# Cross attention and expert layer on eight cores: input halves a quad later, exponential ahead of the head scaling, routing band by transfers

### What is the reference?

```python
def _div_clamp_fp8(x, scale):
    y = jnp.clip(x / scale, -448.0, 448.0).astype(bfloat16)
    return y.astype(float8_e4m3fn).astype(float32)

def xattn(h, cond, ...):
    ln_out = _ln(h, ln_w, ln_b)
    q  = _ln(linear_fp8(ln_out, wq, q_in_scale), qln)      # 16 heads of 128
    k  = _ln(linear_fp8(ln_out, wk, k_in_scale), kln)      # 8 groups
    v  = linear_fp8(ln_out, wv, v_in_scale)
    core = gqa(q, k, v)                                    # softmax(q k / sqrt(128)) v
    qx = _ln(linear_fp8(ln_out, wqx, qx_in_scale), qxln)   # cross queries
    kx, vx = split(cond @ w_kv_x.T); kx = _ln(kx, kxln)
    xout = gqa(qx, kx, vx)
    catq = _div_clamp_fp8(concatenate([core, xout]), proj_smooth)
    return catq @ wproj.T * (proj_in_scale * proj_w_scale)

def ffn(h, ...):                                           # 8 experts of 176, top 2; shared 352
    scores = softmax(h @ gate_w.T); topk_w, topk_idx = top_k(scores, 2); topk_w /= topk_w.sum()
    y = sum over the 2 of topk_w * (silu(h @ w1[e]) * (h @ w3[e])) @ w2[e]
    return y + silu(h @ sw1) * (h @ sw3) @ sw2

x = x + xattn(_layernorm(x), ctx_2048, ...)
x = x + ffn(_layernorm(x), ...)
```

### Which lines change?

Three edits: the split of the cross queries' input in halves (`split_input` for TX, the operations of L763 and L771, two of each) moves from the end of quad 0 to the middle of quad 1, in the slots `yhi` and `ylo`. In quad 0 of tiles 0 and 1, where there is no routing, ScalarE takes the exponential and the evacuation of the values ahead of the head scaling, as it did in quads 1 to 3. And the band is made of zeros by VectorE's memset, into which ten transfers write rows of ones, in place of two selections by GpSimd.

```diff
+        ones_row = sb("ones_row", [NE, I], BF16)
...
+            sp.wait_ge(pad_zeroed, 4)
+            for e in range(NE):
+                sp.dma_start(expert_rows[e:e + 1, I * e:I * e + I], ones_row[e:e + 1, :]).then_inc(band_made, 16)
             residual(1)
-            sp.wait_ge(band_made, 1)
+            sp.wait_ge(band_made, 16 * NE)
             for q in range(1, 4):
                 sp.dma_start(expert_rows[32 * q:32 * q + 32, :], expert_rows[0:32, :]).then_inc(bands_copied, 16)
...
-            def expert_band():
-                rows = expert_rows[0:32, :]
-                pool.wait_ge(pad_zeroed, 3)
-                made(pool.affine_select(out=rows, in_=rows, compare_op=ALU.is_ge, fill=0.0, base=0,
-                                        pattern=[[1, 2 * NU * P]], channel_multiplier=-I))
-                pool.affine_select(out=rows, in_=rows, compare_op=ALU.is_ge, fill=0.0, base=I - 1,
-                                   pattern=[[-1, 2 * NU * P]], channel_multiplier=I).then_inc(band_made, 1)
...
-                if (t, j) == (0, 0):
-                    expert_band()
...
-                if j == 0:
+                routed = ffn(t - 2) and j == 0
+                if routed:
                     scale_cat(0)
                     scale_cat(1)
...
                     act.activation(ex[:, :, :], shifted[:, :, :], ACT.Exp, scale=SCALE).then_inc(exp_done, 1)
-                if j > 0:
+                if not routed:
                     tanh("mid")
                     evac_values()
                     scale_cat(0)
...
-                if j == 0:
+                if routed:
                     tanh("mid")
...
-                if j == 0:
+                if routed:
                     evac_values()
...
-                if j > 0:
+                if not routed:
                     scale_cat(1)
...
-            dve.memset(expert_rows[0:32, :], 1.0).then_inc(pad_zeroed, 1)
+            dve.memset(expert_rows[0:32, :], 0.0).then_inc(pad_zeroed, 1)
+            dve.memset(ones_row[:, :], 1.0).then_inc(pad_zeroed, 1)
...
-                    xhi, xlo = split_input(xx_step, t, (TX,))
...
                 yhi = ylo = nothing
+                if has(t) and j == 1:
+                    yhi, ylo = split_input(xx_step, t, (TX,))
                 if has(t) and has(t + 1) and j == 3:
                     yhi, ylo = split_input(xqkv_step, t + 1, (TQ, TK, TV))
...
                 xpull()
-                xhi()
-                xlo()
```

More of the change, by code:

```diff
@@ L873, in scaled_input @@
                     return last
-                xclip = xbinade = xmagic = xpush = xpull = xhi = xlo = nothing
+                xclip = xbinade = xmagic = xpush = xpull = nothing
                 def first_inputs():
@@ L921, in rank_before @@
                     if due:
-                        dve.wait_ge(const_step, 11)
+                        dve.wait_ge(const_step, 10)
                         dve.wait_ge(gate_step, by(17, t - 2, 7))
@@ L1287, in step @@
                     pe.wait_ge(s_up, 32)
-                    pe.wait_ge(const_step, 11)
-                    pe.wait_ge(pad_zeroed, 3)
+                    pe.wait_ge(const_step, 10)
+                    pe.wait_ge(pad_zeroed, 4)
                     pe.wait_ge(bands_copied, 48)
```

### What does the profiler show before the change?

One profiled execution on the slowest core, in us unless ns is written; L12 is line 12 of the kernel. 1 busy time (PEld: TensorE's weight loads), 2 busy tenths in 40 slices (PEclk: granted clock), 3 DMA queues, 4 the chain that ended last, 5 costly groups with the idle time before them and its releaser, 6 DMA issues.

```text
span 289.1 us, 6284 instructions; the slowest of 8 cores (286.9 to 289.1 us)
## 1 busy us (share of the span) xinstructions
PE 250.5 (87%) x2071; PEld 184.1 (64%) x2071; DVE 226.6 (78%) x737; ACT 171.4 (59%) x406; POOL 164.1 (57%) x335
## 2 busy tenths in 40 slices
PE   1276899868869987999999989998999979999996
PEld 1023554545535564768678766777776759998995
DVE  5977569998988899988687989997758787686441
ACT  2125488596668957693855767865729486521420
POOL 6529979489385946764838174927575371323141
PEclk9997599999979997999999999999999999999999
DMA  4999999970000130000000001000000000000000
GB/s 70 175 201 225 288 312 215 272 130 2 0 0 2 40 67 0 2 1 2 0 3 0 20 1 39 0 2 2 3 0 18 2 18 2 2 2 2 7 14 18
DMA packets 6576, 15.63 MB, mean 54 GB/s; under 512 B 1104, under 2 KB 3248, under 8 KB 6416
## 3 DMA queue, kind: packets, MB, share of 16 engines
q0 software_dynamic: 2304, 5.24, 11.6%
q1 hardware_dynamic: 4240, 9.98, 11.4%
HBM read 19.60 MB, written 0.52 MB: 70 GB/s over the span
## 4 chain that ended last, share of the span: by engine, by line
PE 53%; DVE 26%; ACT 10%; POOL 5%; issue 5%; DMA 1%; DVEq 0%; ACTq 0%; POOLq 0%
PE bank L1240 14%; PE bank L1193 7%; PE bank L1252 7%; PE bank L1202 6%; DVE stats L825 5%; PE bank L1321 5%; PE bank L1165 4%; PE bank L1214 4%; ACT qkT L560 3%; DVE rsum L1059 2%; ACT cat L598 2%; DVE xp L771 2%; PE bank L1365 2%; ACT raw L697 2%; PE bank L1123 2%
## 5 line engine op out<-in xcount | busy, mean ns | idle before, releaser
L1202 PE MATMUL bank<-w_attn,xp 128*128 128x512 f16 x192 | 54.9, 415 | 10.6 <-DVE xp L771 9.6
L1240 PE MATMUL bank<-xnT,w_up 128*128 128x128 f32 x448 | 55.3, 278 | 1.4 <-DVE gu L868 1.4
L465 POOL TENSOR_TENSOR act_ff<-gu,combs 128x256 f32<-128x256 f32 x28 | 21.2, 759 | 61.1 <-DVE gu L868 49.5
L1240 PEld LDWEIGHTS bank<-xnT,w_up 128*128 128x128 f32 x448 | 52.3, 192 | 3.2 <-DVE gu L868 2.2
L825 DVE BATCH_NORM_STATS2 stats<-raw 128x6 f32<-128x128 f32 x192 | 41.0, 277 | 3.5 <-ACT raw L568 3.2
L598 ACT ACTIVATE cat<-bank,inv_smooth 128x128 bf16<-128x128 f32 x128 | 35.7, 382 | 6.4 <-PE bank L1214 6.4
L1165 PEld LDWEIGHTS bank<-ident,raw 128*128 128x128 f32 x192 | 23.8, 147 | 24.5 <-DVE raw L835 8.4
L560 ACT ACTIVATE qkT<-bank,vec,ln_scale 128x512 f32<-128x512 f32 x48 | 37.9, 791 | 0.7 <-PE bank L1165 0.5
L1165 PE MATMUL bank<-ident,raw 128*128 128x128 f32 x192 | 31.0, 286 | 7.8 <-DVE raw L835 4.2
L1202 PEld LDWEIGHTS bank<-w_attn,xp 128*128 128x128 f16 x192 | 18.4, 104 | 28.9 <-issue 14.8
L568 ACT ACTIVATE raw<-bank 128x512 f32<-128x512 f32 x48 | 29.1, 606 | 12.7 <-PE bank L1202 10.4
(11 more groups left out here) (130 smaller groups left out, 451.7 us busy)
## 6 DMA issues: line engine op xcount, KB each, us to landing
w_attn<-in_w_blocks POOLq DMA_DIRECT2D x12, 256.0 KB, 11.4
w_kv<-in_kv_blocks SPq DMA_DIRECT2D x4, 512.0 KB, 10.0
w_proj<-in_proj_blocks POOLq DMA_DIRECT2D x4, 512.0 KB, 13.5
w_up<-in_w1T SPq DMA_DIRECT2D x1, 1760.0 KB, 15.9
w_up<-in_w3T SPq DMA_DIRECT2D x1, 1760.0 KB, 24.0
w_down<-in_w SPq DMA_DIRECT2D x1, 1664.0 KB, 28.4
xin<-in_x SPq DMA_DIRECT2D x4, 128.0 KB, 5.4
cin<-in_cond SPq DMA_DIRECT2D x4, 128.0 KB, 5.6
```

The source lines that it names most:

```text
L1202: last = nc.tensor.matmul(dst, xp[:, ty, part, c, :], w_attn[:, i, c, :], start=(c == 0 and part == 0), stop=(c == KC - 1 and part == 1))
L1240: last = nc.tensor.matmul(dst, w_up[:, w, c, at:at + P], xnT[:, fu % 2, c, :], start=(c == 0), stop=(c == KC - 1))
```

### What were the times without the change?

| what | us |
|---|---|
| median of 3 runs | 290.04 |
| profiled execution, its own time | 290.9 |
| its span, slowest core (core 0) | 289.1 |
| spans of the other cores | 286.9 to 287.7 |
| granted TensorE clock, core 0 and the others | 0.970; 0.982 to 1.000 |
| TensorE matmul busy | 250.5 (87%) |
| VectorE busy | 226.6 (78%) |
| ScalarE busy | 171.4 (59%) |
| GpSimd busy | 164.1 (57%) |
| share of the chain that ended last | PE 53%, DVE 26%, ACT 10%, POOL 5% |

### What was predicted before the run?

TensorE was taken to bound most of a quad of steps, VectorE each tile's first quad, where the edits act. Terms -1.9 - 0.6 + 0.65 = -1.85 us gave 288.2 us, range 286.6 to 289.7.

### Faster or slower?

Faster: a run takes 1.2% less time than it did.

The changed kernel takes 286.5 us (median of 4 runs, 286.43 to 287.2) against 290.04 us before: ratio 0.988, 95% interval 0.9861 to 0.9898. That is 3.5 us faster, where 1.85 us was forecast; the time lies just under the range, whose lower end was 286.6 us.

The account below looks back on a forecast made before the run.

Parts of the forecast that it names:

- tile 1: First quad: exponential put first ends the row sum's 0.83 us wait, input halves leave VectorE's string; about 1.9 us gained.
- the loss of 0.65 us in tile 0's second quad: Low halves come straight before the normalisation, said to be on the chain; about 0.65 us lost.
- the band as zero: Two GpSimd operations of 1.67 us leave a stretch off the chain, transfers have some 60 us; counted zero, memset too.
- tiles 2 and 3: Halves leave the first quads, TensorE nearly full; from its 0.56 us gate product wait, 0.3 us each, 0.6 gained.
- The way to the other side: Low clock from 80 us moves or lengthens, low halves delay four second-quad normalisations by 0.65 us: 290.8 us; slower 0.09.

### Why was the prediction right in direction and half the size?

The kernel went from 290.04 to 286.5 us, and the forecast was 288.2 (286.6 to 289.7).

**Main cause of the gain on a core: moving the two input halves out of the first quads, where VectorE is the limit, into the second, where it has room.** With that edit alone the kernel took 288.1 and 288.53 us, against 289.95 for the kernel before beside it, and the core with the least span of the eight (the least core) fell from 286.96 to 284.55 us; with it alone undone in the changed kernel, the time was 288.34 us and the least core 285.2 us in place of 282.35. Each stage, measured from exponential to exponential, shows its part: tile 1's stretch went from 37.1 to 35.8 us, tile 2's 44.4 to 43.5 (0.36 us of which came back in the quad before it), tile 3's 62.0 to 61.3. This was forecast as 1.1 + 0.6 - 0.65, about 1.05 us; it is 2.4 us on a core and 1.6 to 1.8 us in the time. The exponential's move is second, 1.0 to 1.3 us on the least core; in the time it showed 0.85 us alone and 1.98 us when undone, so the order of the two is clear on a core and not in the time of the slowest one.

- **Right: tile 1.** The forecast was 1.9 us, 0.83 from the row sum that no longer waits for the exponential and 1.1 from the halves. Measured 2.3 us in the profile of the changed kernel. With the exponential's move alone the kernel took 289.10 us against 289.95, which is 0.85 us, and tile 1's stretch got 0.8 us shorter. VectorE's idle time ahead of the row sum, 0.83 us, was a fair price because VectorE's work ran unbroken from there to the operation on which TensorE then stood 2.47 us.

- **Wrong on most cores: the loss of 0.65 us in tile 0's second quad.** The step said that the low halves stand just ahead of VectorE's normalisation, which is on the chain, and so lengthen the time. The chain that was read was that of the slowest core, on which the granted clock was 0.50 to 0.63 from 24 to 36 us; there VectorE's normalisation came last. On a core with the clock at 1.00 from 28 us on, ScalarE's normalisation came last, behind GpSimd's powers. Core 4 of the kernel before, chain of waits:

```profile
33.13 1.08 DVE raw L835 x4
34.21 0.04 issue
34.25 0.67 PE bank L1165 x4
34.92 0.03 issue
34.95 0.02 ACTq L567
34.97 0.05 issue
35.02 1.25 ACT raw L697 x3
```

  The chain hops from VectorE over one group of transposes to ScalarE, whose 4 normalisations (34.62 to 36.27 us) wait for GpSimd's shift; delaying VectorE by half a microsecond leaves their end where it is. With the halves alone moved, VectorE's normalisation on this core began at 33.61 us in place of 33.13, ScalarE's at 34.59 in place of 34.62, and the first two exponentials were 10.76 us apart against 10.78 before. On a core slowed like the one that was read (0.50 granted over 28 to 32 us) the loss does appear: 9.45 us before, 10.02 or 10.03 us on each of four such cores with the halves late. So the cost was sized well for the core that it was read from, and it was taken for the whole kernel, most of whose cores are not slowed there.

- **Wrong: the band as zero.** The step said that the two selections of 1.67 us leave a stretch where GpSimd isn't on the chain. Their own times weren't the question, but what stands behind them in GpSimd's order: on core 4 of the kernel before, the second ended at 30.06 us and the head statistics, ready at 29.16 us, began at 30.04. These feed the powers, the shift and ScalarE's normalisation just named. With the halves alone moved, the chain of waits on core 4 runs through both selections:

```profile
26.67 1.63 POOL expert_rows L406
...
28.38 1.65 POOL expert_rows L408
30.03 0.22 POOL st_a L484
```

  With the band alone by transfers the first two exponentials were 10.21 us apart in place of 10.78. This step too holds for the slowed core alone: where 0.50 was granted over 28 to 32 us the distance was 9.45 us with the selections and 9.44 without. And the forecast counted one more short memset, but not that the large one changed: of zeros it takes 0.81 us, of ones 1.55 us, and VectorE's first statistics, which waited for it, begin 0.1 to 0.5 us earlier (median 0.3), as soon as their input has landed. The Trainium skill ("VectorE: DVE Perf Modes", section "Zero memsets can be issued as uint32 (trn2)") says that a memset costs by the element and that one of zeros can be issued at 4 bytes per element; the trace agrees, with 1792 bf16 elements in 1.55 us and 896 uint32 in 0.81. Together some 0.9 us on the least core (band alone; 1.25 us when it was undone), of which 0.3 us (band alone, interval of the ratio 0.9977 to 1.0003) to 0.6 us (band undone) reach the time.

- **Half the size: tiles 2 and 3.** The forecast took 0.3 us a tile, 0.6 in all, out of one TensorE wait of 0.56 us; the stretches gave 0.4 us in tile 2 (0.8 less the 0.36 that came back in the quad before it) and 0.7 in tile 3. TensorE had two waits for the gate product there, and both shrank. Core 4 in tile 3's second quad, before:

```profile
194.34 2.05 PE L1240 MATMUL bank<-xnT,w_up 128*128 128x128 f32 x16 [0.34 <-DVE gu L868]
198.05 2.05 PE L1240 MATMUL bank<-xnT,w_up 128*128 128x128 f32 x16 [0.56 <-DVE gu L868]
```

  and after, where the first is gone:

```profile
193.48 2.05 PE L1234 MATMUL bank<-xnT,w_up 128*128 128x128 f32 x16 [0.29 <-DVE gu L863]
```

  The sum falls from 0.90 to 0.29 us, which is 0.6 of the 0.7 us by which tile 3's stretch got shorter. The low halves stand ahead of the second product and still don't make it late, as the high ones fit under the exponential.

- **The way to the other side: a clock that falls elsewhere.** The forecast feared that the low stretch from 80 us on would move or lengthen. It went away: seven of eight cores of the kernel before have a clock under 0.9 at 80 to 88 us, behind TensorE's wait of 2.47 us, and none of the 32 cores of the four profiled kernels with the halves late has one (the changed kernel, the two with the band or the exponential put back, and the one with the halves alone moved); with the halves alone moved the wait was 1.28 us. That is worth little, as tile 1's stretch before was 36.9 us on the core without the low clock and 36.9 to 37.1 on the others. A new one came in tile 0. With the halves late TensorE is idle for 1.96 us instead of 1.44 ahead of the normalised heads, and on 8 of 32 cores that stretch then took some 11.65 us instead of 10.1 to 10.8, with the clock at the lower level behind the idle time (granted 0.65 to 0.72 over 36 to 40 us). These are the eight whose clock was at 1.00 from 20 to 32 us; three such cores with the halves early kept it to 44 us. The Trainium skill ("TensorE: Matmul & The Clock Gate", section "What's actually happening") says that the monitor which sets the clock runs free of the kernel, so that the same program is caught at other points from run to run; the trace agrees in that the same code is caught on some cores and not on others. The time is that of the slowest of eight, and the least core won 4.5 us where the measured time won 3.5. This stretch alone doesn't explain the difference: in the profile of the changed kernel the two cores caught there span 284.0 and 284.5 us, and the slowest, with 284.8, is another, with 0.71 and 0.50 granted over 20 to 28 us and 0.69 over 108 to 112 us, where tile 2 took it 44.5 us in place of 43.5.

The sum of what the forecast should have read: 0.9 for the band and the start, 2.3 in tile 1, 0.4 in tile 2, 0.7 in tile 3, and about zero in tile 0 for the halves, 4.3 us on a core.

### What carries over to other kernels?

Before calling an operation free because its engine isn't on the chain, look at the first instruction behind it on that engine: if it starts the moment the operation ends and its input was ready earlier, the operation is on the path of whatever that instruction feeds. Read the chain on a core with an undisturbed clock as well as on the slowest one; a low clock moves the limit to another engine for a stretch, and a cost read there can be free elsewhere (0.58 us there and nothing here), as an operation that is free there can cost elsewhere (nothing and 0.57 us here, for the band). In a kernel whose time is that of the slowest of several cores, compare the least core too: the three edits made alone give 4.3 us there, of the 4.5 us of the whole change, and only 2.7 of 3.5 us in the time.

### What was not expected of the hardware?

- A VectorE memset of 32 x 1792 bf16 took 1.55 us with ones and, issued as 32 x 896 uint32, 0.81 us with zeros; at the head of the program this let the first statistics begin 0.1 to 0.5 us earlier, depending on when the input had landed.
- The ten transfers of 0.3 KB each landed a median of 27.8 us after their issue, though the three copies of 112 KB behind them took 2.3 us: they were issued from 32.1 us on, right behind the load of 1.7 MB that itself took 28.1 us (core 2). There was room here, as the copies that read the band are issued at 95.5 us.
- A low clock stretch ahead of tile 0's second quad (granted 0.78 and 0.80 over 20 to 28 us on core 4 of the changed kernel, span 282.2 us) cost the core next to nothing (its first exponential was the earliest of the eight, at 31.12 us, and 31.73 on a core without the low stretch), and one behind the idle time of 1.96 us (0.92 and 0.66 over 32 to 40 us) cost 1.6 us (core 3, span 284.5 us): 11.66 us between the first two exponentials in place of 10.07. So what such a stretch costs depends on where it falls.
